# Cross-attention and lookup-table FFN on eight cores: the second halves of k and q in the ramp, and the order of the loads in turns 2 to 8

### Which function is being tuned?

```python
def xattn(target, source, tmask, smask):          # per core: 2 batches, SIZE = 256, T = S = 512, 16 heads of 16
    q = einsum('oc,bct->bot', Wq, target) + bq; k, v = likewise from source
    dot = einsum('bhdt,bhds->bhts', q, k) / sqrt(16)
    mask = tmask[:, :, :, None] * smask[:, :, None, :]
    dot = mask * dot - (1 - mask) * 1e6
    return einsum('bhts,bhds->bhdt', softmax(dot) * mask, v).reshape(b, 256, t)

def ffn(x):                                        # 512 -> 1376 -> 512
    gate, up = x @ lut[gate_idx].T, x @ lut[up_idx].T
    return (silu(gate) * up) @ lut[down_idx].T

x = x + xattn(layernorm(x), ctx, mask, mask)
x = x + ffn(layernorm(x))
```

### What was edited?

The second half of k of batch 0 is projected whole behind the transposed mask, instead of in two pieces around the stacking of qs and ks. VectorE cuts q's low part ahead of taking k's rows. The raise of q's second half on ScalarE goes behind the first exponent, and its cuts on VectorE from turn 0 to turn 1. SyncE stacks k and q of slot 2 apart (k ahead of the turns, q in turn 2) and those of slot 3 too (k in turn 4, q in turn 8). Batch 1's context load goes from turn 5 to turn 7, behind the landing of the second set of maxima and ahead of the spread of words. GpSimd spreads the mask of slot 3 in turn 8 instead of ahead of the turns.

```diff
--- before.py
+++ after.py
@@ -77,7 +77,6 @@
 FIRST_STEPS = ((8,), (9,), (10,), (11, 12), (13, 14), (15,), (16,), (17,), (18,), (19, 20), (21,), (22,), (23,))
 EARLY = 6
 NEXT_JOBS = {9: ("k", 0), 11: ("q", 0), 17: ("v", 0), 19: ("v", 1), 25: ("k", 1), 27: ("q", 1)}
-STACK_TURNS = (4, 5)
 MAX_TURNS = ((6, 13, 21, 29), (5, 13, 21))
 
 TWICE = (57, 59, 61)
@@ -469,10 +468,11 @@
                 sp.dma_start(cm[:], ctx[bass.ds(b, 1), :, :].rearrange("o (p t) f -> p (o t) f", p=P)
                              ).then_inc(ctx_in, 16)
 
-            def stack(b, s, readers):
+            def stack(b, s, readers, names="kq"):
 
                 half, g2 = s // 2, s % 2
-                for which, name in enumerate("kq"):
+                for name in names:
+                    which = "kq".index(name)
                     dst, parts = {"q": (qs, QPART), "k": (ks, KPART)}[name]
                     src = parts_of(name, b, half)
                     sp.wait_ge(parts_rdy, b * 4 + 2 * half + which + 1)
@@ -504,7 +504,7 @@
                 spread_words(sp, j)
             sp.wait_ge(max0_in, 32)
             sp.wait_ge(hold_done, len(HELD))
-            stack(0, 2, 0)
+            stack(0, 2, 0, "k")
 
             def load_group(n):
 
@@ -514,16 +514,23 @@
 
             def body(b, par, last=False):
                 for turn in range(TURNS):
+                    if b == 0 and turn == QTURNS - 1:
+                        sp.wait_ge(max_in, 32)
+                        load_context(1, 1)
                     for j in range(REPS, -(-GROUPS // 2)):
                         if spread_turn(j) + (j == REPS + 1) == b * TURNS + turn:
-                            if j == REPS + 1:
-                                sp.wait_ge(max_in, 32)
                             spread_words(sp, j)
+                    if turn == 2 and not last:
+                        stack(0, 2, 0, "q")
                     if turn == 3 and not last:
                         load_rows(1)
-                    if turn == 5 and not last:
-                        load_context(1, 1)
-                    if turn == STACK_TURNS[b]:
+                    if turn == 4 and not last:
+                        stack(0, 3, 0, "k")
+                    if turn == 8 and not last:
+                        sp.wait_ge(stack_in[3], NSTACK // 2)
+                        settle(sp, settled)
+                        stack(0, 3, 0, "q")
+                    if turn == 5 and last:
                         stack(b, 3, b * TURNS)
                     if turn in (2, 10, 18, 26):
                         gather(b, turn // QTURNS)
@@ -615,8 +622,7 @@
             mask_values(0, 0, 0)
             pool.wait_ge(max0_in, 32)
             pool.wait_ge(mrow_out, 16 * (2 * MASKS + B))
-            for s in (2, 3):
-                spread_mask(pool, 0, s)
+            spread_mask(pool, 0, 2)
             for k in range(FIRST_GROUPS, FIRST_GROUPS + IDXS):
                 load_indices(k)
 
@@ -669,6 +675,8 @@
                 for turn in range(TURNS):
                     if turn == 0:
                         load_tm(b, par)
+                    if b == 0 and turn == 8:
+                        spread_mask(pool, 0, 3)
                     if b == 0 and turn == 10:
                         mask_values(0, 0, 1)
                     if turn == 9 and not last:
@@ -713,8 +721,8 @@
 
                 act.wait_ge(pv_done, n * 4 + 4)
                 if n == 0:
-                    for s in (2, 3):
-                        act.wait_ge(stack_in[s], NSTACK)
+                    act.wait_ge(stack_in[2], NSTACK)
+                    act.wait_ge(stack_in[3], NSTACK // 2)
                 wait(act, gathered[p2], before * GATHER)
                 act.activation(o_sb[:, p2, :], ps_o[:], ACT.Copy).then_inc(o_rdy, 1)
 
@@ -768,6 +776,8 @@
                         wait(act, pv_done, b * 16 + (g - 1))
                     act.activation(probs[:, g % 2, 2 * pp:2 * pp + 2, :], ps_t[:], ACT.Exp,
                                    scale=0.25).then_inc(exp_done, 1)
+                    if (b, m) == (0, 0):
+                        raise_part(("q", 0, 1))
                     if m - 1 in MAX_TURNS[b]:
                         max_rows(act, b * 4 + MAX_TURNS[b].index(m - 1) + 1)
                     for n in looks_at(b, m):
@@ -799,7 +809,6 @@
             max_rows(act, 0)
             raise_part(("k", 0, 1))
             take_stack(("qs", 0, 1))
-            raise_part(("q", 0, 1))
             act.wait_ge(blank_out, 16)
             batches(body)
 
@@ -1019,8 +1028,8 @@
             take_rows(0, 0, 0, "q")
             mask_low()
             cut_high(("q", 0, 0), 0)
+            cut_low(dve, ("q", 0, 0), 0)
             take_rows(0, 0, 0, "k")
-            cut_low(dve, ("q", 0, 0), 0)
             full(("mask", 0, 0))
             dve.tensor_copy(mcol[:].rearrange("p b j -> p (b j)"), place_of(("mask", 0, 0))[:, 0:B * 4]
                             ).then_inc(ring_out, 1)
@@ -1093,7 +1102,7 @@
                     for k in range(1, GROUPS):
                         if hot_turn(k, 0) == b * TURNS + m:
                             hot(k, 0)
-                    if m == 0 and not last:
+                    if m == 1 and not last:
                         cut_high(("q", 0, 1), 3)
                         cut_low(dve, ("q", 0, 1), 3)
                     if m == 30 and not last:
@@ -1271,9 +1280,7 @@
             for e in FIRST:
                 fill(e)
                 if e == ("mask", 0, 0):
-                    project(*HELD[0], pieces=(1,))
-                if e == ("ks", 0, 0):
-                    project(*HELD[0], pieces=(3,)).then_inc(hold_done, 1)
+                    project(*HELD[0]).then_inc(hold_done, 1)
                 if e[0] == "step" and e[2] in (1, 2, 3, 4):
                     ins = project(*HELD[1], pieces=(e[2] - 1,))
                     if e[2] == 4:
```

### What does the profiler show before the change?

One profiled execution on the slowest core, in us unless ns is written; L12 is line 12 of the kernel. 1 busy time (PEld: TensorE's weight loads), 2 busy tenths in 40 slices (PEclk: granted clock), 3 DMA queues, 4 the chain that ended last, 5 costly groups with the idle time before them and its releaser, 6 DMA issues.

```text
span 284.5 us, 6159 instructions; the slowest of 8 cores (282.0 to 284.5 us)
## 1 busy us (share of the span) xinstructions
PE 269.4 (95%) x2448; PEld 141.2 (50%) x2448; DVE 196.8 (69%) x333; ACT 150.4 (53%) x223; POOL 77.4 (27%) x112
## 2 busy tenths in 40 slices
PE   8789979699999999899999999999899999999995
PEld 3256533133345333333333332437788656888764
DVE  7769899948976967999989998710764642454311
ACT  1382687646885885888897988775111020111100
POOL 7418441431432233681134401240240100000000
PEclk9999999979999999999999999999999999999999
DMA  5949399893498556499986664311112010000001
GB/s 122 239 107 328 118 261 329 247 332 91 142 279 254 192 191 216 144 239 302 263 300 224 179 219 150 90 47 56 53 63 76 0 39 37 0 3 2 0 37 38
DMA packets 23132, 42.75 MB, mean 150 GB/s; under 512 B 4716, under 2 KB 6964, under 8 KB 23104
## 3 DMA queue, kind: packets, MB, share of 16 engines
q1 hardware_dynamic: 16384, 27.73, 30.2%
q0 software_dynamic: 5024, 13.69, 16.9%
q10 hardware_dynamic: 1696, 0.94, 1.3%
HBM read 16.84 MB, written 2.51 MB: 68 GB/s over the span
## 4 chain that ended last, share of the span: by engine, by line
PE 67%; DVE 13%; issue 7%; DMA 7%; SPq 2%; ACTq 1%; ACT 1%; POOL 0%; DVEq 0%
PE ps_j L1186 14%; PE ps_u L1352 9%; PE ps_d L1369 9%; PE ps_g L1352 9%; PE ps_s L1194 8%; PE ps_o L1259 6%; DVE mx L916 4%; PE ps_t L1194 4%; DVE onehot L927 4%; DMA qs<-mt 3%; DMA wk_sb<-wk 3%; PE ps_s L1169 3%; PE ps_s L1164 1%; PE ps_g L1369 1%; SPq L418 1%
## 5 line engine op out<-in xcount | busy, mean ns | idle before, releaser
L916 DVE TENSOR_REDUCE mx<-ps_s 128x2 f32<-128x1024 f32 x64 | 76.6, 1218 | 8.3 <-PE ps_s L1194 8.1
L769 ACT ACTIVATE probs<-ps_t 128x1024 f32<-128x1024 f32 x64 | 65.5, 1023 | 28.7 <-PE ps_t L1194 27.3
L1186 PE MATMUL ps_j<-onehot,diag 128*32 128x512 fp8e4 (+1 forms) x1008 | 66.4, 384 | 1.3 <-DVE onehot L927 0.7
L927 DVE TENSOR_SCALAR onehot<-spread,bits 128x1024 uint32<-128x1024 uint32 (+1 forms) x66 | 49.3, 780 | 1.8 <-PE ps_s L1186 0.9
L776 ACT ACTIVATE w<-ps_j 128x512 f16<-128x512 f32 (+1 forms) x63 | 37.4, 594 | 5.4 <-PE ps_j L1186 3.2
L1186 PEld LDWEIGHTS ps_j<-onehot,diag 128*32 128x32 f16 x1008 | 21.3, 96 | 36.1 <-issue 13.7
L580 POOL DMA_DIRECT2D idx_sb<-idx x33 | 22.0, 667 | 53.4 <-ACT words L435 52.7
L821 ACT ACTIVATE sil<-ps_g,scales 128x256 f32<-128x256 f32 (+1 forms) x22 | 10.4, 473 | 49.3 <-PE ps_g L1352 46.2
L1194 PE MATMUL ps_s<-ks,qs 64*128 64x512 f32 x128 | 31.8, 495 | 2.2 <-DVE mx L916 2.2
L1352 PE MATMUL ps_u<-xt,w 128*128 128x256 f16 (+1 forms) x264 | 32.4, 273 | 1.0 <-DVE hf L1127 1.0
L1259 PE MATMUL ps_o<-probs,vt 128*17 128x512 f32 x256 | 33.2, 594 | 0.1
(11 more groups left out here) (147 smaller groups left out, 232.6 us busy)
## 6 DMA issues: line engine op xcount, KB each, us to landing
spread<-words SPq DMA_DIRECT2D x64, 256.0 KB, 4.1
idx_sb<-idx POOLq DMA_DIRECT2D x32, 256.0 KB, 4.5
ks<-kp SPq DMA_DIRECT2D x12, 128.0 KB, 3.7
qs<-qp SPq DMA_DIRECT2D x12, 128.0 KB, 3.6
xn<-x SPq DMA_DIRECT2D x2, 512.0 KB, 5.1
cm<-ctx SPq DMA_DIRECT2D x2, 512.0 KB, 7.3
num<-o_sb SPq DMA_DIRECT2D x32, 32.0 KB
rows<-x POOLq DMA_DIRECT2D x4, 256.0 KB, 3.4
```

The source lines that it names most:

```text
L769: act.activation(probs[:, g % 2, 2 * pp:2 * pp + 2, :], ps_t[:], ACT.Exp, scale=0.25).then_inc(exp_done, 1)
L916: dve.tensor_reduce(mx[:, s % 2, col:16:8], place_of(("step", b, n)), X, ALU.max).then_inc(ring_out, 1)
L927: ins = dve.tensor_scalar(onehot[:, k % 2, t, :, 0:n], half, (3, 1)[t], bits16[:].bitcast(U32), (ALU.logical_shift_left, ALU.logical_shift ...
L1186: ins = pe.matmul(look_place(n)[Q * g:Q * g + Q, 0:wide], diag[:, part, e, :], ones[:, e // 2:2 * wide:2], start=e == 0, stop=e == LQ - 1)
```

### What were the times without the change?

| | |
|---|---|
| median of 3 runs | 288.97 us (288.26 to 289.07) |
| profiled execution | 286.29 us, span 284.5 us on its slowest core (core 2) |
| spans of the 8 cores | 282.0 to 284.5 us |
| TensorE busy | 269.4 us, 95% of the span |
| VectorE busy | 196.8 us, 69% |
| ScalarE busy | 150.4 us, 53% |
| granted TensorE clock | 0.994 and 0.993 on cores 0 and 2, 1.000 on the others |

### Faster or slower?

The kernel now needs 1.7% more time.

The changed kernel took 293.43 us (median of 4 runs, 292.49 to 294.98) against 288.64 us before (288.26 to 289.07): a ratio of 1.0171, interval 1.0122 to 1.0219, so 1.7% slower, about 4.8 us. The profiled execution of the changed kernel took 292.49 us. I had forecast 287.4 us, between 285.9 and 289.2.

What follows compares the result with a forecast made beforehand. The prediction took VectorE to bound 30 to 58 us and TensorE to be saturated later; 0.25 (ramp) + 2.3 (maxima wait) - 1.0 (context wait) = about 1.55 us less, giving 287.4 us, 8 times in 10 between 285.9 and 289.2.

Steps and rivals of the forecast that it cites:

- VectorE sets the pace from 30 to 58 us: From 30 to 58 us VectorE is busy about 13.8 of each 14 us, so the exponent's earlier start gains nothing.
- The ramp gains 0.25 us: In the ramp, stacks start about 0.55 us later but the first ring step skips the projection wait: net 0.25 us gained.
- Most of the wait for the maxima, about 2.3 us, goes: In turn 8, moving the context load and q's slot 3 stack removes about 2.3 of TensorE's 2.56 us wait.
- The context, issued at about 55 us, lands in 5 to 6 us: In turn 9, k's projection, at about 59.7 us, waits about 1 us for the context, estimated to land in 5 to 6 us.
- The way to the other side: Context lands after 63 us, the whole wait moves to turn 9: about 290.0 us; no chance of its own given.
- The late one-hot words: Part of the strongest rival: the one-hot words also come late in turn 10; no separate size or chance given.
- The chance of 0.11: For the whole kernel, the chance given to a time slower by over 0.3%.

### Why was the prediction wrong?

**The main cause of the measured loss** is the late load of the second batch's context, from which its k is projected in turn 9. It was issued only when the second set of row maxima, a small transfer that the first scores of turn 8 need, had landed, 5.5 us later than before (55.68 instead of 50.23 us on core 2). It took 8.4 us to land, and the projection of k in turn 9 needed it at 59 us: TensorE stood still for 5.0 to 6.0 us on all eight cores. With that load alone moved in the kernel before, the time was 293.22 us; with that load alone put back in the changed kernel, 286.49 us (ratio 0.991 to before, 0.9872 to 0.9948). The quotient 1.0171 / 0.991 = 1.026 puts the price of the move at about 7.5 us and all the rest of the change at a gain of about 2.6 us, as long as the context is early. In that run it was also issued 3.1 us earlier than before on core 2, so it isn't quite the old place. In the kernel before the same move cost less (ratio 1.011, 1.0047 to 1.0173), and the rest of the change showed no gain on top of it (293.22 us without it, 293.43 with it): the two shares don't simply add.

Point by point:

- **VectorE sets the pace from 30 to 58 us, so the earlier exponent wins nothing there.** Right. The first exponent starts at 33.80 instead of 35.29 us, but the eighth set of transposed scores comes at 51.69 instead of 51.77.
- **The ramp gains 0.25 us.** Too much. The first reduction of the ring starts at 19.85 instead of 19.91 us on core 2. TensorE no longer runs a projection behind the stacks, but k's stack now starts at 17.59 instead of 17.02 us, as VectorE cuts k later.
- **Most of the wait for the maxima, about 2.3 us, goes with the context out of their way.** Right in kind, too large in size: the wait of TensorE fell from 2.56 to 0.85 us on the core that I read, and from 1.5 to 2.7 us to 0.8 to 1.0 us over the eight cores. With the context alone moved, and the stacks left where they were, it was 0.7 to 1.1 us, so the context load was the obstacle.
- **The context, issued at about 55 us, lands in 5 to 6 us, and TensorE waits about 1 us in turn 9.** This is the step that failed. The issue came when I said, but the landing took 8.2 to 9.2 us and the wait was 5.0 to 6.0 us. My 5 to 6 us were an estimate from the crowding, below what the same load had taken in the kernel before (5.7 to 7.3 us over the cores), and it overlooked what goes directly ahead of the context in the same load: a mask row of 2 KB that is spread to 128 partitions, 256 KB in all. With that row sent ahead in turn 4, and the context as late as ever, the landing was 5.3 to 6.5 us, the wait 1.8 to 2.9 us and the time 289.67 us (ratio 1.0035, 1.0016 to 1.0054). The mask row's share of the landing is thus about 2.7 us (medians of the eight cores, 8.5 and 5.8). Even without it the wait was not the 1 us of my sum, as TensorE came for the context at 58.70 us on core 2 and not at 59.7 (see below), and the kernel was 0.35% slower than before, not 0.5% faster: the right landing alone doesn't bring the forecast about. The moved mask spread of slot 3 is not what made it late: with it back in the ramp the landing was still 7.6 to 9.0 us and the kernel took 292.34 us.
- **What the sum left out: the clock.** I counted the wait alone. While TensorE stands still the granted clock falls. Windows of the changed kernel, core 2:

```profile
55.00:60.00 5.00, 3.62 (x40) 1.42 (x40) 4.82 (x9) 3.35 (x5) 4.89 (x7) 1.00 0.70 101
60.00:64.00 4.00, 0.00 (x0) 0.00 (x0) 0.33 (x1) 0.00 (x0) 0.00 (x0) 0.77 1.00 355
64.00:68.00 4.00, 3.78 (x6) 1.27 (x6) 0.00 (x0) 0.00 (x0) 0.00 (x0) 0.50 1.01 315
```

  It is 1.00 up to 60 us, falls in the idle stretch and is at 0.50, the lower level of 1.2 GHz and not 2.4, from 64 to 68 us: the projection took 3.75 instead of 1.98 us. With the wait filled by 24 matmuls that nobody reads, the clock stayed at 1.00, the projection took 1.88 us, and the time fell from 293.43 to 291.22 us. So some 2.2 us of the loss are the clock's and not the wait's (the ratios to before, 1.0171 and 1.0092, have intervals that just overlap). The Trainium skill, "TensorE: Matmul & The Clock Gate", section "What's actually happening", says that the throttled state is the default and that activity releases it; the trace agrees, with 0.50 behind an idle stretch and 1.00 behind the fillers.
- **Left out as well: the clock in the kernel before.** On core 2 its own wait for the maxima, 2.56 us, was followed by half clock from 59 to 62 us. Windows of the kernel before, core 2:

```profile
55.00:60.00 5.00, 2.89 (x30) 1.21 (x34) 3.75 (x9) 2.16 (x4) 4.07 (x5) 0.87 0.80 280
60.00:64.00 4.00, 4.00 (x24) 1.22 (x16) 1.66 (x2) 1.26 (x2) 0.00 (x0) 0.74 0.99 368
```

  From the first scores behind the maxima to the projection it took 4.97 us there (57.11 to 62.08), and 3.6 us on the six cores whose clock stayed at 1.00. I took the projection's old start less the wait, and so put TensorE's coming for the context at 59.7 us; it came at 58.99.
- **The way to the other side.** The prediction named the right mechanism as its strongest rival (the context in after 63 us, the wait moved to turn 9), and priced it at 290.0 us. It landed at about 64 us, and the rival's price lacked the clock too. The late one-hot words, its other part, don't show: nothing on core 2 waits for a DMA from 68 to 80 us. The chance of 0.11 was too small: TensorE came for the context 3.3 us after its issue (58.99 against 55.68 us), and the same load had taken 6.3 us in the kernel before.

The account of core 2: TensorE gets the maxima 1.8 us earlier and needs 1.3 us less from there to the projection, then waits 5.2 us and loses 1.8 us in the projection at half clock. So the projection ends 3.9 us later than before (67.97 against 64.06), and the whole span is 6.2 us longer. About 2 us of that is a later wait for maxima, at 165 us, which only this core has at that size. On the other seven cores the projection ends 5.3 to 6.9 us later, and the spans are 5.7 to 7.3 us longer, so nearly the whole loss is there by then. What exactly makes up the 2.6 us that the rest of the change gains isn't settled: on seven of the eight cores the wait for the maxima was 0.3 to 1.4 us shorter than before with the context early (the eighth waited longer), and the remainder wasn't tried by itself.

### What carries over to other kernels?

When a load is moved out of the way of a small urgent transfer, ask when its own reader comes: issue time plus the landing as the trace shows it for that load, with what is queued ahead of it. Here both ends were narrow. Behind the maxima the load was 5 us late, beside them it held them up for 3.4 to 6.3 us, and the good place was well ahead of both (issued at 46.5 us, 286.49 us in all). An idle stretch of TensorE can cost more than its length, as the clock falls (5.2 us of waiting cost another 1.8 us in the next projection); price it with the matmuls behind it at half speed. Shorter waits were not all alike: in the kernel before 2.56 us on core 2 brought the half clock, 2.72 us on core 5 did not.

### What did the runs show of the hardware?

- DMA engines that are busy don't for that reason move much data. From 55 to 60 us the changed kernel's DMA engines were 0.70 busy at 101 GB/s, in the next 4 us 1.00 busy at 355 GB/s (the windows above). In the first 4 us from the issue of the late load, the eight cores moved 34 to 110 GB/s each in the changed kernel, and 93 to 200 GB/s with the mask row sent earlier. The 93 GB/s, at a busy share of 0.57, show that the row isn't the whole reason. What else slows the start of a burst that eight cores send at about the same time stays open.
- A small transfer on a queue of its own is not safe from a large one on another. The maxima, 2 times 8 KB on ScalarE's queue, took 3.2 to 3.4 us from issue until TensorE went on when the context load went behind them, 3.8 to 5.1 us with the context issued 1.5 to 3.4 us earlier, and 5.8 to 8.7 us when it was issued with them (eight cores each, seven in the last case). The Trainium skill, "DMA: Bandwidth & Descriptors", section "Queues, rings and completion order", says that each engine takes turns between the queues by the packet. These times don't contradict it, and they show that taking turns doesn't make the small one quick.
